# Last layer of a four-layer block: the widenings out of PSUM and their product with the filter's factors move to VectorE

## The chip, the cores and the metric

One core of a Trainium2 chip. The metric is the device time of one execution in microseconds, here the median of three runs.

## The reference

The input x is 8 x 64 x 256 x 256, fp32. Four layers follow one another, each x = x + layer(groupnorm(x)): a spectral convolution, a dilated convolution in four groups, a 7x7 depthwise convolution with mish, and the last layer, which the change touches:

```python
def _L3_conv_ref(x, w_in, w_dw, fft_filter, w_out):
    p = 8
    x = jnp.einsum('bchw,oc->bohw', x, w_in)                  # 64 -> 384 channels
    B, C, H, W = x.shape
    xp = x.reshape(B, C, H // p, p, W // p, p).transpose(0, 1, 2, 4, 3, 5)
    xf = jnp.fft.rfft2(xp) * fft_filter                       # a factor for each channel and frequency
    xp = jnp.fft.irfft2(xf, s=(p, p))
    x = xp.transpose(0, 1, 2, 4, 3, 5).reshape(B, C, H, W)
    x = lax.conv_general_dilated(x, w_dw, window_strides=(1, 1), padding=[(1, 1), (1, 1)], feature_group_count=C)
    x1, x2 = jnp.split(x, 2, axis=1)
    x = jax.nn.gelu(x1, approximate=False) * x2
    return jnp.einsum('bchw,oc->bohw', x, w_out)              # 192 -> 64 channels
```

## The kernel before

The last layer is one function, patch_filter_block (from L1290 on). It works in strips of 8 rows: 32 strips an image, 8 images, 256 strips. A strip is 32 patches of 8x8 pixels. The order of the work is written out by hand: each engine has a function step(ended, conv, made, begun), which is called once a strip and works at four strips at once, in four states: ended = q - 1, conv = q, made = q + 2, begun = q + 3. Loops on the engines run over it, 12 strips to a turn. Engines are tied by semaphores alone.

What happens to a strip, with the engine and the line of the operation:

- normalise (ScalarE, L1665), turn (TensorE transposes, L1507, into ps_y) and turn_copy (ScalarE, L1676, to SBUF);
- transform (TensorE, L1518, into ps_x): 64 pixels to 64 real frequency coefficients; spectrum_copy (ScalarE, L1685);
- project(ps, k, j) (TensorE, L1526): 64 to 384 channels for the patches of half k and group j, for two sets f, into PSUM, frequencies on the partitions. j runs from 0 to 3 and the output alternates between ps_x (even j) and ps_y (odd j), two banks each. So project j + 2 has to wait until the result of j has left PSUM;
- wide_copy (ScalarE, L1695): that result, 128 x 768 elements, to wide[k][:, :, j, :] in SBUF. It counts wide_ready up. "Widening" is this way out of PSUM;
- scale(strip, k) (VectorE, L1813): two products in place, wide[k] times gain, 128 x 1536 elements each; gain holds the filter's factor of each frequency and channel. It counts wide_scaled up;
- invert(ps, k, ct) (TensorE, L1536): frequencies back to pixels, for three tiles of 128 channels, after wide_scaled; grid_copy (ScalarE, L1704) and halo_copies (L1721, L1722) fill the image strip grid[i];
- taps(i, ct) (TensorE, L1549): the 3x3 depthwise convolution of channel tiles 0 and 1, 9 taps, into ps_conv, 9.75 us a tile; then gelu (ScalarE, L1734) and gate (VectorE, L1822: gelu times the other half out of PSUM);
- channel tile 2 goes another way: base (ScalarE, L1745) and 8 tap operations on VectorE (L1832), each waiting for the one before, for two halves h; side_gelu (ScalarE, L1756 to L1759) and multiply (VectorE, L1840);
- output (TensorE, L1560 and L1566) into ps_conv, add_x (VectorE, L1848: plus x, into x_res), and SyncE's store.

TensorE's order in a step: taps(conv, 0); invert(made, k = 0); turn(begun); project(made, k = 1, j = 0 to 3); taps(conv, 1); transform(begun); invert(made, k = 1); output(ended); project(begun, k = 0, j = 0 to 3). ScalarE's wide copies stand at the matching places of its own order: those of k = 1 behind turn_copy, those of k = 0 at the end of the step, behind halo_copies. On VectorE scale(made, 0) opens the step; scale(made, 1) stands behind tap 6 of half 1 of ended; add_x(ended) and tap 4 of half 0 of conv close it.

Of the kernel before, what the change touches and what calls it, by code (L numbers as in the profile page):

```python
# [8 lines left out]
ALU = mybir.AluOpType  # L9
ACT = mybir.ActivationFunctionType  # L10
# [3 lines left out]
P = 128  # L14
# [1265 lines left out]
CIN = 384  # L1280


def patch_filter_block(nc, x, y, consts, w_in, w_dw, filt, w_out, stats_dram, B):
# [9 lines left out]
    NJ = 4  # L1293
    CTS = CIN // P
# [8 lines left out]
    with Stage(nc, "l3") as s:  # L1303
# [31 lines left out]
        y_stored = s.sem("y_stored")  # L1335
        normed_ready = s.sem("normed_ready")
        may_start = s.sem("may_start")
        turned_done = s.sem("turned_done")
        turned_ready = s.sem("turned_ready")
        spectrum_done = s.sem("spectrum_done")  # L1340
        spectrum_ready = s.sem("spectrum_ready")
        wide_done = s.sem("wide_done")
        wide_ready = s.sem("wide_ready")
        wide_scaled = s.sem("wide_scaled")
        grid_done = s.sem("grid_done")
        grid_ready = s.sem("grid_ready")
        halo_ready = s.sem("halo_ready")
# [15 lines left out]
        def number(strip):  # L1363
            return strip[0] * S + strip[1]
# [129 lines left out]
        def _(pe):  # L1494
# [76 lines left out]
            def step(ended, conv, made, begun):  # L1571
# [13 lines left out]
                    go()  # L1585
                    taps(ci, 0)
                if made:
                    pe.wait_ge(wide_scaled, n * 2 + 1)
                    go()
                    invert(ps_x, 0, 0)  # L1590
                    invert(ps_y, 0, 1)
                    pe.wait_ge(grid_ready, n * GRIDS + 1)
                    go()
                    invert(ps_x, 0, 2)
# [20 lines left out]
                    go()  # L1615
                    taps(ci, 1)
                if made:
                    pe.wait_ge(wide_scaled, n * 2 + 2)
                if begun:
                    pe.wait_ge(turned_ready, m + 1)  # L1620
                    go()
# [32 lines left out]
        def _(act):  # L1654
# [24 lines left out]
            def spectrum_copy(strip):  # L1679
                m = number(strip)  # L1680
                act.wait_ge(spectrum_done, (m + 1) * SPECTRUM_TILES)
                if not (isinstance(m, int) and m == 0):
# [2 lines left out]
                nc.scalar.activation(spectrum[:, :, :, :, :].rearrange("p k j a b -> p a (k j) b"),  # L1685
                                     ps_x[:, :, :].rearrange("p a (j b) -> p a j b", b=PX), ACT.Copy
                                     ).then_inc(spectrum_ready, 1)

            def wide_copy(strip, ps, k, j):
                n = number(strip)  # L1690
                act.wait_ge(wide_done, (n * WIDES + k * NJ + j + 1) * WIDE_TILES)
                if j == 0 and not (isinstance(n, int) and n == 0):
                    act.wait_ge(grid_done, ((n - 1) * GRIDS + (k + 1) * CTS) * GRID_TILES)
                nc.scalar.sem_inc(may_start, 1)
                nc.scalar.activation(wide[k][:, :, j, :], ps[:, :, 0:CIN], ACT.Copy).then_inc(wide_ready, 1)  # L1695

            def grid_copy(strip, ps, k, ct):
                n, i = number(strip), strip[2]
# [63 lines left out]
            def step(ended, conv, made, begun):  # L1762
                if begun:
                    normalise(begun)
                if ended:
                    base(ended, 1)
                if conv:
                    gelu(conv, 0)
                if made:
                    grid_copy(made, ps_x, 0, 0)  # L1770
                    grid_copy(made, ps_y, 0, 1)
                    grid_copy(made, ps_x, 0, 2)
                if begun:
                    turn_copy(begun)
                if made:
                    for j in range(NJ):
                        wide_copy(made, ps_y if j % 2 else ps_x, 1, j)
                if ended:
                    side_gelu(ended, 0)
                    side_gelu(ended, 1)  # L1780
                if conv:
                    base(conv, 0)
                    gelu(conv, 1)
                if begun:
                    spectrum_copy(begun)
                if made:
                    grid_copy(made, ps_y, 1, 0)
                    grid_copy(made, ps_x, 1, 1)
                    grid_copy(made, ps_y, 1, 2)
                    halo_copies(made)  # L1790
                if begun:
                    for j in range(NJ):
                        wide_copy(begun, ps_y if j % 2 else ps_x, 0, j)

            steps(act, step)

# [1 line left out]
        def _(dve):  # L1798
# [7 lines left out]
            nc.vector.tensor_copy(gain[:, :], ps_x[:, 0, 0:CIN]).then_inc(setup_ready, 1)  # L1806
            dve.wait_ge(setup_ready, SETUPS)

            def scale(strip, k):
                n = number(strip)  # L1810
                dve.wait_ge(wide_ready, n * WIDES + (k + 1) * NJ)
                for f in range(2):
                    last = nc.vector.tensor_tensor(wide[k][:, f, :, :], wide[k][:, f, :, :],  # L1813
                                                   gain[:, :].unsqueeze(1).broadcast_to([P, NJ, CIN]), ALU.mult)
                last.then_inc(wide_scaled, 1)

            def gate(strip, ct):
                q, i = number(strip), strip[2]
# [30 lines left out]
                                        ).then_inc(y_ready, 1)  # L1849

            def step(ended, conv, made, begun):
                if made:
                    scale(made, 0)
                if ended:
                    for t in range(5, CHAIN):
                        tap(ended, 0, t)
                    for t in range(0, 2):
                        tap(ended, 1, t)
                if conv:
                    gate(conv, 0)  # L1860
                if ended:
                    for t in range(2, 7):
                        tap(ended, 1, t)
                if made:
                    scale(made, 1)
                if ended:
                    tap(ended, 1, 7)
                    multiply(ended, 0)
                    multiply(ended, 1)
                if conv:  # L1870
                    gate(conv, 1)
                    for t in range(0, 4):
                        tap(conv, 0, t)
                if ended:
                    add_x(ended)
                if conv:
                    tap(conv, 0, 4)

# [107 lines left out]
```

## Time and profile before

| | us |
|---|---|
| median of 3 runs | 17348.62 |
| the runs | 17309.0, 17350.78, 17348.62 |
| the profiled execution | 17308.98 |
| its span, first to last instruction | 17307.3 |
| busy: TensorE, VectorE, ScalarE | 14900.0, 11768.9, 8795.1 |

The profile is of one execution. Busy time is the time in which an engine had an instruction running; matmuls are pipelined and their ends are modelled. In the rows, PE is TensorE, PEld its weight loads, DVE VectorE, ACT ScalarE, SPq SyncE's queue. L1526 is line 1526 of the kernel. An arrow "out<-in" names the tile written and the tiles read. A bracket behind a row tells how long the engine was idle before it and what released it; "issue" is a time in which it waited for nothing that the profile shows.

### The profile page before, as it was taken

What the parts mean: (1) busy time and instruction counts of PE and PEld (TensorE: products, weight loads), DVE (VectorE), ACT (ScalarE), POOL (GpSimd) and SP (SyncE); (2) the same over time, 40 slices, a digit from 0 to 9 for tenths busy, and PEclk for the clock granted to TensorE, in tenths of its full rate; (3) what the DMA queues carried; (4) which work ended last, traced back from release to release, by engine and by line L of the source; (5) the groups of instructions that cost most, each with busy time, mean ns of one, the idle gap of its engine ahead of it and who ended that gap; (6) DMA issues with size and microseconds to landing.
All of it is one profiled execution on the core that took longest, in us unless ns stands there. A gap on an engine that the chain in (4) does not pass through costs nothing.

```text
span 17307.3 us, 764719 instructions
## 1 busy us (share of the span) xinstructions
PE 14900.0 (86%) x346258; PEld 9109.0 (53%) x346258; DVE 11768.9 (68%) x12554; ACT 8795.1 (51%) x10416; POOL 143.6 (1%) x155
## 2 busy tenths in 40 slices
PE   9888999876777679898889889888898888888988
PEld 9744566422222255555555555555555555555555
DVE  5588455544444457777777777777777777777777
ACT  1111111266666655555555555555555555555554
POOL 0011000000000000000000000000000000000000
PEclk9899999988888899999999999999999999999999
DMA  6599767655545411111111111111111111111111
GB/s 213 183 330 316 167 167 177 144 107 107 112 106 111 100 35 40 40 40 40 40 40 40 39 37 43 38 40 40 40 40 40 40 40 40 40 39 39 42 38 37
DMA packets 1566913, 1457.12 MB, mean 84 GB/s; under 512 B 639076, under 2 KB 1509044, under 8 KB 1553588
## 3 DMA queue, kind: packets, MB, share of 16 engines
q1 hardware_dynamic: 1528628, 1269.99, 30.2%
q0 software_dynamic: 35072, 138.42, 2.3%
q8 instruction: 2733, 44.78, 1.1%
q14 instruction: 480, 3.93, 0.1%
HBM read 867.04 MB, written 541.08 MB: 81 GB/s over the span
## 4 chain that ended last, share of the span: by engine, by line
PE 49%; ACT 7%; issue 7%; DVE 1%; ACTq 0%; DMA 0%; SPq 0%; DVEq 0%
PE l_ps_conv L1549 29%; PE l_ps_x L1526 4%; PE l_ps_x L1536 4%; PE l_ps_conv L1560 3%; PE l_ps_y L1526 3%; PE l_ps_y L1536 3%; ACT l_wide L1695 2%; ACT l_grid L1704 2%; PE l_ps_conv L1566 2%; ACT l_spectrum L1685 1%; ACT l_gated L1734 1%; ACT l_turned L1676 1%; PE l_ps_y L1507 1%; PE l_ps_x L1518 0%; DVE l_acc L1832 0%
## 5 line engine op out<-in xcount | busy, mean ns | idle before, releaser
L1832 DVE SCALAR_TENSOR_TENSOR l_acc<-l_grid,l_w_dw,l_acc 128x1024 f32<-128x1024 f32 x4096 | 5230.2, 1282 | 91.7
L1549 PE MATMUL l_ps_conv<-l_grid,l_diag 32*32 32x512 f32 x147456 | 5116.5, 601 | 103.3 <-issue 92.8
L1549 PEld LDWEIGHTS l_ps_conv<-l_grid,l_diag 32*32 32x32 f32 x147456 | 2928.3, 103 | 2107.1 <-issue 1061.3
L1813 DVE TENSOR_TENSOR l_wide<-l_wide,l_gain 128x1536 f32<-128x1536 f32 x1024 | 1754.8, 1755 | 1187.4 <-ACT l_wide L1695 1186.4
L1168 PE MATMUL dw_ps<-dw_padded,dw_band 64*64 64x512 f32 x14336 | 1624.2, 608 | 417.7 <-DVE dw_gate L1226 355.7
L1734 ACT ACTIVATE l_gated<-l_ps_conv 128x512 f32<-128x512 f32 x1024 | 556.1, 595 | 2381.8 <-PE l_ps_conv L1549 2286.8
L851 PE MATMUL dil_ps<-dil_normed,dil_taps 64*32 64x512 f32 (+1 forms) x25200 | 1531.6, 595 | 113.4 <-ACT dil_normed L824 95.1
L1168 PEld LDWEIGHTS dw_ps<-dw_padded,dw_band 64*64 64x64 f32 x14336 | 594.5, 137 | 1411.8 <-issue 1406.3
L851 PEld LDWEIGHTS dil_ps<-dil_normed,dil_taps 64*32 64x32 f32 x25200 | 929.9, 106 | 715.0 <-issue 540.2
L1536 PE MATMUL l_ps_x<-l_to_pixel,l_wide 64*64 64x64 f32 x49152 | 979.7, 222 | 336.9 <-issue 127.3
L1822 DVE TENSOR_TENSOR l_gated<-l_gated,l_ps_conv 128x512 f32<-128x512 f32 x1024 | 656.8, 683 | 867.2 <-ACT l_gated L1734 865.6
L1536 PEld LDWEIGHTS l_ps_x<-l_to_pixel,l_wide 64*64 64x64 f32 x49152 | 852.0, 135 | 619.3 <-issue 614.6
L1695 ACT ACTIVATE l_wide<-l_ps_x 128x768 f32<-128x768 f32 x1024 | 830.5, 811 | 678.8 <-PE l_ps_x L1526 672.3
L1536 PE MATMUL l_ps_y<-l_to_pixel,l_wide 64*64 64x64 f32 x49152 | 962.1, 220 | 234.7 <-issue 215.2
L1526 PE MATMUL l_ps_x<-l_w_in,l_spectrum 64*128 64x384 f32 x4096 | 942.9, 531 | 250.8 <-ACT l_wide L1695 171.9
L1704 ACT ACTIVATE l_grid<-l_ps_x 128x512 f32<-128x512 f32 x1536 | 915.5, 657 | 369.0 <-PE l_ps_x L1536 361.0
L1704 ACT ACTIVATE l_grid<-l_ps_y 128x512 f32<-128x512 f32 x1536 | 915.4, 661 | 258.2 <-PE l_ps_y L1536 254.7
L1218 DVE TENSOR_SCALAR dw_gate<-dw_gate 128x1024 f32<-128x1024 f32 (+1 forms) x320 | 197.8, 636 | 1226.5 <-ACT dw_gate L1141 1226.5
L1536 PEld LDWEIGHTS l_ps_y<-l_to_pixel,l_wide 64*64 64x64 f32 x49152 | 855.3, 135 | 286.1 <-issue 280.2
L1526 PE MATMUL l_ps_y<-l_w_in,l_spectrum 64*128 64x384 f32 x4096 | 912.1, 513 | 82.5 <-ACT l_turned L1676 43.6
L824 ACT ACTIVATE dil_normed<-dil_raw,dil_norm_of 128x1024 f32<-128x1024 f32 (+3 forms) x80 | 265.2, 3373 | 1320.5 <-DMA dil_raw<-x 1019.1
L897 DVE SCALAR_TENSOR_TENSOR dil_raw<-dil_ps,dil_bias,dil_raw 128x512 f32<-128x512 f32 x560 | 420.3, 750 | 743.4 <-PE dil_ps L851 743.4
(134 smaller groups left out, 15811.1 us busy)
## 6 DMA issues: line engine op xcount, KB each, us to landing
fwd_x<-in_x SPq DMA_DIRECT2D x128, 1024.0 KB, 7.5
inv_x<-in_x SPq DMA_DIRECT2D x128, 1024.0 KB, 13.8
x<-inv_x POOLq DMA_DIRECT2D x128, 1024.0 KB, 9.2
dw_x<-x SPq DMA_DIRECT2D x512, 256.0 KB, 5.1
l_x_in<-x SPq DMA_DIRECT2D x512, 256.0 KB, 4.9
l_x_res<-x SPq DMA_DIRECT2D x512, 256.0 KB
out_y<-l_x_res SPq DMA_DIRECT2D x512, 256.0 KB, 3.2
x<-dw_x SPq DMA_DIRECT2D x384, 224.0 KB
```

The source lines that it names most:

```text
L851: last = nc.tensor.matmul(ps[m % NPS][32 * j:32 * j + 32, f0 - c0:f1 - c0, :], taps[64 * h:64 * h + 64, g, kw, 32 * j:32 * j + 32], normed ...
L1168: last = nc.tensor.matmul(bank[out:out + HB, d, :, :], band[rows, kw, :], padded[i][rows, v, 2 * d:2 * d + 2, kw:kw + W], start=(kw == 0), ...
L1526: nc.tensor.matmul(ps[:, f, 0:CIN], spectrum[f * C:(f + 1) * C, k, j, :, :].rearrange("p a b -> p (a b)"), w_in_s[f * C:(f + 1) * C, :], s ...
L1536: last = nc.tensor.matmul(ps[h * C:(h + 1) * C, p, at:at + PX], wide[k][p * PX:(p + 1) * PX, f, j, ct * P + h * C:ct * P + (h + 1) * C], t ...
L1549: last = nc.tensor.matmul(ps_conv[jp, g, :, :], diag[gp, ct, t, :], grid[i][gp, ct, 2 * j + kh:2 * j + kh + 2, kw:kw + W], start=(t == 0), ...
L1560: nc.tensor.matmul(ps_conv[e * C:(e + 1) * C, j, 0, :], w_out_s[jp, a, :], gated[i % 2][a // 2][jp, a % 2, e, :], start=(a == 0), stop=False)
L1695: nc.scalar.activation(wide[k][:, :, j, :], ps[:, :, 0:CIN], ACT.Copy).then_inc(wide_ready, 1)
L1704: last = nc.scalar.activation(patches(i, k, ct, p), ps[:, p, :].rearrange("p (j r c) -> p j r c", r=PATCH, c=PATCH), ACT.Copy)
L1734: nc.scalar.activation(gated[i % 2][ct][:, a, :, :], ps_conv[:, a, :, :], ACT.Gelu).then_inc(gelu_ready, 1)
L1813: last = nc.vector.tensor_tensor(wide[k][:, f, :, :], wide[k][:, f, :, :], gain[:, :].unsqueeze(1).broadcast_to([P, NJ, CIN]), ALU.mult)
L1822: last = nc.vector.tensor_tensor(here, here, ps_conv[:, 2 + a, :, :], ALU.mult)
L1832: nc.vector.scalar_tensor_tensor(acc[h][:, :, :], grid[i][:, PTS, h * HR + kh:h * HR + kh + HR, kw:kw + W], w_dw_s[:, PTS, t:t + 1], acc[h ...
```

## The change

The engine that takes the projections out of PSUM is now VectorE, with one tensor product for each: 128 x 768 elements from PSUM times gain, the two sets f in one instruction, written to wide[k]. ScalarE's wide_copy goes, and with it VectorE's scale and the semaphore wide_scaled. TensorE's projections wait for the same counts of wide_ready as before; its inverse transforms wait for the last of the four widenings of their half. A semaphore may_widen takes the place of may_start in front of the new instruction. VectorE's order in a step is written anew: the widenings of k = 1 stand behind tap 5 of half 1 of ended, those of k = 0 behind add_x, and taps and the second gate change places around them.

```diff
-                    pe.wait_ge(wide_scaled, n * 2 + 1)
+                    pe.wait_ge(wide_ready, n * WIDES + NJ)
...
-                    pe.wait_ge(wide_scaled, n * 2 + 2)
+                    pe.wait_ge(wide_ready, n * WIDES + 2 * NJ)
...
-            def wide_copy(strip, ps, k, j):
-                n = number(strip)
-                act.wait_ge(wide_done, (n * WIDES + k * NJ + j + 1) * WIDE_TILES)
-                if j == 0 and not (isinstance(n, int) and n == 0):
-                    act.wait_ge(grid_done, ((n - 1) * GRIDS + (k + 1) * CTS) * GRID_TILES)
-                nc.scalar.sem_inc(may_start, 1)
-                nc.scalar.activation(wide[k][:, :, j, :], ps[:, :, 0:CIN], ACT.Copy).then_inc(wide_ready, 1)
...
-                if made:
-                    for j in range(NJ):
-                        wide_copy(made, ps_y if j % 2 else ps_x, 1, j)
...
-                if begun:
-                    for j in range(NJ):
-                        wide_copy(begun, ps_y if j % 2 else ps_x, 0, j)
...
-            def scale(strip, k):
+            def widen(strip, ps, k, j):
+
                 n = number(strip)
-                dve.wait_ge(wide_ready, n * WIDES + (k + 1) * NJ)
-                for f in range(2):
-                    last = nc.vector.tensor_tensor(wide[k][:, f, :, :], wide[k][:, f, :, :],
-                                                   gain[:, :].unsqueeze(1).broadcast_to([P, NJ, CIN]), ALU.mult)
-                last.then_inc(wide_scaled, 1)
+                dve.wait_ge(wide_done, (n * WIDES + k * NJ + j + 1) * WIDE_TILES)
+                if j == 0 and not (isinstance(n, int) and n == 0):
+                    dve.wait_ge(grid_done, ((n - 1) * GRIDS + (k + 1) * CTS) * GRID_TILES)
+                nc.vector.sem_inc(may_widen, 1)
+                nc.vector.tensor_tensor(wide[k][:, :, j, :], ps[:, :, 0:CIN],
+                                        gain[:, :].unsqueeze(1).broadcast_to([P, 2, CIN]), ALU.mult
+                                        ).then_inc(wide_ready, 1)
...
             def step(ended, conv, made, begun):
-                if made:
-                    scale(made, 0)
                 if ended:
                     for t in range(5, CHAIN):
                         tap(ended, 0, t)
-                    for t in range(0, 2):
+                    for t in range(0, 4):
                         tap(ended, 1, t)
                 if conv:
                     gate(conv, 0)
                 if ended:
-                    for t in range(2, 7):
-                        tap(ended, 1, t)
+                    tap(ended, 1, 4)
+                    tap(ended, 1, 5)
                 if made:
-                    scale(made, 1)
+                    for j in range(NJ):
+                        widen(made, ps_y if j % 2 else ps_x, 1, j)
                 if ended:
+                    tap(ended, 1, 6)
                     tap(ended, 1, 7)
                     multiply(ended, 0)
                     multiply(ended, 1)
                 if conv:
+                    for t in range(0, 3):
+                        tap(conv, 0, t)
                     gate(conv, 1)
-                    for t in range(0, 4):
-                        tap(conv, 0, t)
+                    tap(conv, 0, 3)
                 if ended:
                     add_x(ended)
+                if begun:
+                    for j in range(NJ):
+                        widen(begun, ps_y if j % 2 else ps_x, 0, j)
                 if conv:
                     tap(conv, 0, 4)
```

## Rows read from the trace of the kernel before

**Rows 1.** The page's part 1: busy us, share of the span, instructions, by engine.

```profile
PE 14900.0 (86%) x346258; PEld 9109.0 (53%) x346258; DVE 11768.9 (68%) x12554; ACT 8795.1 (51%) x10416; POOL 143.6 (1%) x155
```

**Rows 2.** The page's part 4: shares of the span in the chain that ended last.

```profile
PE 49%; ACT 7%; issue 7%; DVE 1%; ACTq 0%; DMA 0%; SPq 0%; DVEq 0%
```

**Rows 3.** Busy us (instructions) by engine, clock, DMA share and GB/s, 6400 to 16900.

```profile
6400.00:16900.00 10500.00, 9397.84 (x275987) 5869.10 (x275995) 7955.32 (x6512) 6121.22 (x8200) 0.00 (x0) 0.99 0.18 40
```

**Rows 4.** Waits, 6400 to 16900: who waited for whom, us, times, longest us.

```profile
PE l_ps_y L1536 <- issue: 210.6, 267, 2.0
...
PE l_ps_x L1526 <- ACT l_wide L1695: 159.7, 359, 0.6
PE l_ps_x L1536 <- issue: 118.0, 200, 1.5
...
ACT l_wide L1695 <- PE l_ps_y L1526: 101.4, 254, 0.8
...
PE l_ps_y L1526 <- ACT l_wide L1695: 34.1, 104, 0.4
```

**Rows 5.** Timeline, half 0: start us, us, engine, line, operation, count, idle before.

```profile
10074.99 1.23 DVE L1848 TENSOR_TENSOR l_x_res<-l_ps_conv,l_x_res 128x1024 f32<-128x1024 f32 x1 [3.15 <-PE l_ps_conv L1566]
...
10075.85 0.81 ACT L1695 ACTIVATE l_wide<-l_ps_x 128x768 f32<-128x768 f32 x1 [2.48 <-PE l_ps_x L1526]
10076.13 1.28 DVE L1832 SCALAR_TENSOR_TENSOR l_acc<-l_grid,l_w_dw,l_acc 128x1024 f32<-128x1024 f32 x1
...
10076.55 0.81 ACT L1695 ACTIVATE l_wide<-l_ps_y 128x768 f32<-128x768 f32 x1
...
10076.80 0.92 PE L1526 MATMUL l_ps_x<-l_w_in,l_spectrum 64*128 64x384 f32 x4 [0.57 <-ACT l_wide L1695]
...
10077.52 0.90 PE L1526 MATMUL l_ps_y<-l_w_in,l_spectrum 64*128 64x384 f32 x4
...
10078.35 9.75 PE L1549 MATMUL l_ps_conv<-l_grid,l_diag 32*32 32x512 f32 x288
```

**Rows 6.** Timeline, half 1 in the step that follows rows 5.

```profile
10094.81 0.92 PE L1526 MATMUL l_ps_x<-l_w_in,l_spectrum 64*128 64x384 f32 x4 [0.47 <-ACT l_grid L1704]
...
10095.94 0.81 ACT L1695 ACTIVATE l_wide<-l_ps_x 128x768 f32<-128x768 f32 x1 [0.36 <-PE l_ps_x L1526]
10096.76 0.81 ACT L1695 ACTIVATE l_wide<-l_ps_y 128x768 f32<-128x768 f32 x1
...
10097.72 0.92 PE L1526 MATMUL l_ps_y<-l_w_in,l_spectrum 64*128 64x384 f32 x4
```

**Rows 7.** Instructions of a line: count, duration ns min/median/max, first and last start.

```profile
L1695 ACT ACTIVATE l_wide<-l_ps_x x1024: 790/811/814, 6098.3 to 17194.8; 128x768 f32<-128x768 f32 x171
...
L1813 DVE TENSOR_TENSOR l_wide<-l_wide,l_gain x1024: 1748/1757/1761, 6102.7 to 17198.1; 128x1536 f32<-128x1536 f32 x171
...
L1848 DVE TENSOR_TENSOR l_x_res<-l_ps_conv,l_x_res x256: 1217/1225/1226, 6251.1 to 17301.7; 128x1024 f32<-128x1024 f32 x128
...
L1822 DVE TENSOR_TENSOR l_gated<-l_gated,l_ps_conv x1024: 678/680/691, 6183.9 to 17271.8; 128x512 f32<-128x512 f32 x171
```

**Rows 8.** Timeline: the order around taps, gates and the widenings of half 1.

```profile
10010.05 9.75 PE L1549 MATMUL l_ps_conv<-l_grid,l_diag 32*32 32x512 f32 x288
...
10015.63 2.52 DVE L1840 TENSOR_TENSOR l_product<-l_product,l_acc 64x1024 f32<-64x1024 f32 x2
...
10020.10 1.09 ACT L1734 ACTIVATE l_gated<-l_ps_conv 128x512 f32<-128x512 f32 x2 [1.54 <-PE l_ps_conv L1549]
...
10021.93 5.24 DVE L1832 SCALAR_TENSOR_TENSOR l_acc<-l_grid,l_w_dw,l_acc 128x1024 f32<-128x1024 f32 x4
...
16132.90 1.70 PE L1549 MATMUL l_ps_conv<-l_grid,l_diag 32*32 32x512 f32 x35
...
16149.09 0.81 ACT L1695 ACTIVATE l_wide<-l_ps_x 128x768 f32<-128x768 f32 x1
```

**Rows 9.** Timeline of another layer: a VectorE operation with one source.

```profile
5018.58 0.69 DVE L1218 TENSOR_SCALAR dw_gate<-dw_gate 128x1024 f32<-128x1024 f32 x1 [0.48 <-ACT dw_gate L1141]
```

More of the change, by code:

```diff
@@ L1337, in patch_filter_block @@
         may_start = s.sem("may_start")
+        may_widen = s.sem("may_widen")
         turned_done = s.sem("turned_done")
@@ L1343, in patch_filter_block @@
         wide_ready = s.sem("wide_ready")
-        wide_scaled = s.sem("wide_scaled")
         grid_done = s.sem("grid_done")
```

## The prediction

> **What bounds the kernel now.** I read the page's busy table first: TensorE is busy for 86% of the span, VectorE for 68%, ScalarE for 51% [rows 1]; and the chain that ended last is nearly half TensorE, with ScalarE 7% and VectorE 1% [rows 2]. The change touches only the last layer, so the second view is the stretch from 6400 to 16900 us, all of it last layer: TensorE 9398 of 10500 us (90%), VectorE 76%, ScalarE 58%, granted clock 0.99 [rows 3], which is the 2.4 GHz level nearly throughout. TensorE takes its work in program order and is the bound; what counts is where it idles. The third view is the list of waits. TensorE waits for the widening copies 359 and 104 times, 194 us in that stretch [rows 4]; that is the only wait of TensorE that the edit changes. The time it sits at "issue" in the inverse transforms (211 and 118 us) is nobody's wait [rows 4]. There are 256 strips (L1848 runs 256 times, the first at 6251, the last at 17302 [rows 7]), so a step of the steady state takes 43.3 us, and 0.1 us more per step is 26 us.
>
> The fourth view, the timeline, shows the two places in a step. Half 0 (k = 0) comes at the end: project 0, project 1, then project 2 as soon as copy 0 is out of PSUM, project 3 as soon as copy 1 is out, then 9.75 us of taps [rows 5]. Half 1 is the same pattern in the middle of the step [rows 6]. Call T0 the start of the taps behind half 0 and T1 that of the taps behind half 1.
>
> **What goes at no gain.** ScalarE loses 8 copies of 0.81 us a step [rows 7], 6.5 us of 43.3. VectorE loses 4 products of 1.755 us [rows 7], 7.0 us, and gets 8 widenings. The products give TensorE nothing: they end in the first quarter of the following 9.75 us of taps, and their consumer comes behind these taps. ScalarE gives TensorE nothing either: the copies that TensorE waits for (grid, spectrum, turned) stand in ScalarE's order behind its gelus or behind one another, never behind a widening, and ScalarE is idle when each widening of half 0 becomes possible. So the relief lies beside the path on both engines.
>
> **What a widening costs on VectorE.** No row shows this form. The two products that read PSUM bound it from both sides: 512 elements 0.680 us, 1024 elements 1.225 us [rows 7]. Both are one slope with a fixed part, and the product removed, with 1536 elements from SBUF and the same broadcast factor, lies on it (1.757). The midpoint for 768 is 0.953, and I take 0.955; ScalarE's copy takes 0.811. The next VectorE instruction can start 0.09 before the one in front ends (10076.13 against 10074.99 + 1.23 [rows 5]), so a second widening starts 0.87 behind the first; on ScalarE it is 0.70 (10075.85, 10076.55 [rows 5]). I take the hop to TensorE as unchanged; in the trace it is 0.14 us behind ScalarE (10075.85 + 0.81 to 10076.80 [rows 5]).
>
> The Trainium skill speaks against this change here: "VectorE: DVE Perf Modes", section "The TRN2 errata", gives PSUM to SBUF as 172 + elements cycles of 1.2 GHz on ScalarE and 120 + elements cycles of 0.96 GHz on VectorE. For 768 elements that is an estimate of 783 and 925 ns: ScalarE is the quicker engine to empty PSUM. ScalarE's row here is 811. By the page's pair the difference would be 0.142 in place of 0.144, and the sum would move by under 2 us.
>
> **Half 0: a new wait.** In VectorE's new order the widenings stand behind add_x (L1848). add_x is released by the last output product and starts at 10074.99 for 1.23 us [rows 5]. ScalarE began copy 0 at 10075.85 while add_x still ran. VectorE can begin at 10076.13 at the earliest, where its tap begins now [rows 5]. That is 0.28 later. It happens in every step, as the last output product always stands just ahead of the projections in TensorE's order.
> - widening 0 ends 0.28 + 0.145 = 0.425 later, and project 2 with it;
> - widening 1 starts 0.87 instead of 0.70 behind, and takes 0.145 longer: 0.28 + 0.16 + 0.145 = 0.585 later (0.16 for the starts, rounded down from 0.17), and project 3 with it (now at 10077.52, 0.16 behind the end of copy 1 [rows 5]);
> - the taps start 0.83 behind project 3, as now [rows 5].
> So T0 moves by 0.585 us. The 253 steps that have both add_x and widenings give 253 x 0.585 = 148 us.
>
> **Half 1: only the longer instruction.** Copy 0 waits for project 0 (10094.81, copy at 10095.94), copy 1 follows 0.82 behind, when project 1 is also just out [rows 6]. On VectorE: +0.145 from the second instruction's length, and up to 0.05 where its start would come 0.87 behind the first. Where copy 1 waits for project 1 (254 times over both halves, 101 us [rows 4]) only the 0.145 is left. Mean 0.16: 256 x 0.16 = 41 us. In some strips copy 0 stands behind the turn copy on ScalarE (16149.09 [rows 8]) and would start sooner on VectorE, but project 3 hangs on widening 1, so nothing comes of it.
>
> **Is VectorE there in time?** Its load goes from 32.8 to 32.8 - 7.0 + 8 x 0.955 = 33.4 us of 43.3. Widening 3 of half 0 ends at T0 + 1.2. Then come 8 taps at 1.31 (four in 5.24 [rows 8]), the first gate and 2 taps: 10 x 1.31 + 1.28 = 14.4. VectorE is free at T0 + 15.6 at worst, and needs no wait at the gate, since the gelus start at taps + 10.05 (10010.05, 10020.10 [rows 8]) and end at + 11.1 while VectorE arrives at + 11.7. The first widening of half 1 is wanted at T0 + 17.6 in the strip of rows 5 and 6, and at T0 + 16.19 in about the quickest strip (16132.90 to 16149.09 [rows 8]). So the slack is 0.6 to 2.0 us. Behind half 1 the order is 2 taps, 2 multiplies of 2.52 us together [rows 8], 3 taps: from T1 + 1.2 to about T1 + 10.3, and the second gate's gelu is ready at T1 + 10.7. The waits put into VectorE's queue there hold back only taps and multiplies; their readers (side gelus, base, output) have microseconds to spare. add_x stays where it was, so SyncE's stores and loads move only with the strip.
>
> **Sum.** 148 + 41 = 189 us. Against the profiled execution (17308.98 us, span 17307.3) that is 17498; against the median of the three runs, 17348.6, it is 17538. I forecast 17535, since two of three runs lie at the upper figure. With the neighbouring rows as the ends of a widening's cost: at 0.68, project 2 of half 0 is still 0.15 late and project 3 can't close up on it (they are 0.72 apart now), so half 0 is +0.15 and half 1 -0.13, in all +5 us; at 1.225, half 0 is 0.28 + 0.44 + 0.415 = +1.13 and half 1 about +0.6, in all +440 (17749 to 17789). The slope between three rows makes either end far; within 0.03 of 0.955 the sum is 189 plus or minus 23.
>
> **Rivals.**
> - *The wait is paid back (no change).* TensorE has about 330 us of "issue" idle in its inverse transforms alone [rows 4]. If three quarters of the added wait let the instruction supply get ahead and came back there, the result would be within 50 us: 17309 to 17399 by either base. Against it: the new waits stand directly ahead of 9.75 us of taps, and no issue idle of that size stands between them and the taps; the supply gets ahead in the taps anyway. Chance 0.11.
> - *VectorE is late for half 1 (slower still).* The first widening of half 1 stands behind 10 taps and a gate with 0.6 to 2.0 us to spare. If taps or gate ran 3 us late, 1 to 2 us a step would fall on TensorE: 189 + 256 x 1 = 445, so 17754 to 17794. From 0.6 us of lateness it begins to count. Nothing in the trace makes them late. Chance 0.07.
> - *The product out of PSUM is quick (faster).* One row of VectorE shows two elements a cycle: 1024 in 0.69 us, an operation with one source [rows 9]. If the widening ran at that rate it would take 0.55 us. Half 1 would gain 0.26 a step; half 0 would still start 0.28 late and end at +0.02: -67 + 5 = -62 us, 17247 to 17287. It decides below about 0.67 us, where the sum changes its sign. Both products with a PSUM source run at the slow rate [rows 7]. Chance 0.04.
>
> On the third, the Trainium skill, same page, section "The perf-mode tier table", caps a product of two tensors in fp32, and any product with a PSUM operand, at one element a cycle: by it that rival is out.
>
> **How the numbers follow.** Forecast 0.78 and late VectorE 0.07, both slower: 0.85. Paid back 0.11, which is no change, within 0.3% (about what a measurement of this kernel can tell from no change). Quick product 0.04: faster by over 0.3%. The range leaves out the faster case, most of the no-change case and the late VectorE: 17430 to 17690.
>
> **What would show it.** In the profile after: widenings on VectorE of 0.95 us, the first starting 1.14 behind add_x's start; TensorE's wait for them up from 194 to about 370 us in such a stretch; a step of 44.0 us; ScalarE near 43%; VectorE at 76%; the clock at 0.99; issue idle unchanged. Wrong would be: a widening under 0.7 us; a VectorE that reaches half 1 late (its idle time before the first widening of half 1 gone in many strips); or issue idle down by more than 100 us.

## The result, and the profile after

The changed kernel takes 17456.1 us (median of 4, 17447.41 to 17471.43) against 17343.0 for the kernel before in the same comparison: ratio 1.0070, 95% interval 1.0053 to 1.0087. That is +113 us by the medians and +121 by the ratio. The direction was forecast, and the time lies inside the range; the sum of +189 us was too high. The profiled execution took 17447.41 us, 138 more than the one of before.

The same stretch as [rows 3], by engine (TensorE, its weight loads, VectorE, ScalarE, GpSimd), then clock, DMA share, GB/s:

```profile
6400.00:16900.00 10500.00, 9306.12 (x272438) 5806.34 (x272410) 7962.62 (x7383) 4553.84 (x6190) 0.00 (x0) 0.99 0.18 39
```

TensorE is less busy by 92 us in the same time, ScalarE fell from 58% to 43%, VectorE stayed at 76% and the clock at 0.99. So the change costs idle time of TensorE, and the waits in that stretch (who waited for whom, us in total, times, longest) say for whom:

```profile
PE l_ps_x L1526 <- DVE l_wide L1802: 314.2, 405, 1.0
...
PE l_ps_y L1536 <- issue: 182.5, 219, 2.0
...
PE l_ps_x L1536 <- issue: 103.6, 180, 1.1
...
PE l_ps_y L1526 <- DVE l_wide L1802: 22.0, 71, 0.4
```

The wait for the widenings rose from 194 [rows 4] to 336 us, where about 370 was expected. The issue idle of the inverse transforms, which was expected to stay, fell from 329 [rows 4] to 286 us. Half 0 in the timeline, to be laid beside [rows 5]:

```profile
10036.08 0.92 PE L1526 MATMUL l_ps_x<-l_w_in,l_spectrum 64*128 64x384 f32 x4
10036.41 1.23 DVE L1837 TENSOR_TENSOR l_x_res<-l_ps_conv,l_x_res 128x1024 f32<-128x1024 f32 x1 [6.98 <-PE l_ps_conv L1566]
...
10037.55 0.95 DVE L1802 TENSOR_TENSOR l_wide<-l_ps_x,l_gain 128x768 f32<-128x768 f32 x1
...
10038.42 0.95 DVE L1802 TENSOR_TENSOR l_wide<-l_ps_y,l_gain 128x768 f32<-128x768 f32 x1
...
10038.65 0.92 PE L1526 MATMUL l_ps_x<-l_w_in,l_spectrum 64*128 64x384 f32 x4 [1.00 <-DVE l_wide L1802]
...
10040.36 9.75 PE L1549 MATMUL l_ps_conv<-l_grid,l_diag 32*32 32x512 f32 x288
```

add_x (L1837) starts 0.33 us behind project 0 and the first widening 1.14 behind add_x, with no idle between: it waits for its engine, not for TensorE. TensorE idles 1.00 us ahead of project 2, where it idled 0.57 [rows 5]. The new instruction takes what the slope gave, 0.95 us (ns min/median/max):

```profile
L1802 DVE TENSOR_TENSOR l_wide<-l_ps_x,l_gain x1024: 945/957/960, 6108.7 to 17333.5; 128x768 f32<-128x768 f32 x171
```

To see where a step grew I cut the timeline of each profile at TensorE's first matmul of each phase and took the mean over the 252 whole steps (246 or more in each kernel below). The kernel before has 43.51 us a step, the changed one 44.08. Each column but the last two is the time between two such starts; "project 0 to taps" is half 0's. They give 256 steps' worth of the difference from before, in us:

| kernel | project 0 to taps | first taps | invert half 0 | turn | project half 1 | second taps, transform, invert half 1, output | sum |
|---|---|---|---|---|---|---|---|
| changed | +145 | -16 | -26 | +7 | +44 | -6 | +148 |
| half0_vector | +145 | +4 | -42 | +11 | -15 | -15 | +88 |
| half1_vector | +1 | +27 | -11 | -1 | +72 | -6 | +82 |
| extra_copy | +97 | -4 | -36 | +7 | -10 | +1 | +56 |
| small_add | +82 | -22 | -70 | +1 | +45 | +1 | +37 |
| plain_copy | +146 | -9 | -35 | +6 | +41 | -4 | +144 |
| split_half1 | +6 | +32 | -32 | +2 | -17 | +2 | -7 |
| less_traffic | -15 | -114 | -153 | +35 | -34 | -18 | -299 |
| less_traffic_extra | +91 | -108 | -155 | +31 | -34 | -1 | -176 |
| moved_load | -9 | +1 | -93 | +7 | -10 | +57 | -46 |
| changed_moved_load | +146 | -52 | -135 | +19 | +28 | +57 | +63 |
| split_moved_load | +7 | +18 | -103 | +7 | -36 | +67 | -40 |
| add_between | +169 | -53 | +149 | +5 | +72 | -10 | +331 |

The kernels were timed in four groups, the kernels of each on one chip beside before, whose median was 17343, 17307, 17323 and 17375 us in them. The only profile of before is of the first group (17309 us, its fastest). The ratios below, against before in the same group, tell by how much a kernel moved; the table tells which phase moved. Its sums lie within 30 us of the ratios in the first three groups. In the fourth (the last four rows) they lie 44 to 75 us above them, since before took 17375 us there; those four rows are safer against one another than against before.

### The profile page after: what moved, and what is told of

It is laid out like the page before. It is cut to its first block and busy times, and to the rows that moved or that the text cites. A ratio compares the mean times of both kernels' runs of the same rounds, so it can differ in the third digit from the quotient of the medians.

```text
span 17445.7 us, 763746 instructions
## 1 busy us (share of the span) xinstructions
PE 14929.6 (86%) x346258; PEld 9017.1 (52%) x346258; DVE 11886.3 (68%) x13578; ACT 7195.1 (41%) x8368; POOL 143.8 (1%) x155
## 5 line engine op out<-in xcount | busy, mean ns | idle before, releaser
L1802 DVE TENSOR_TENSOR l_wide<-l_ps_x,l_gain 128x768 f32<-128x768 f32 x1024 | 977.8, 955 | 736.4 <-PE l_ps_x L1526 734.6
L1837 DVE TENSOR_TENSOR l_x_res<-l_ps_conv,l_x_res 128x1024 f32<-128x1024 f32 x256 | 313.5, 1225 | 1612.0 <-PE l_ps_conv L1566 916.4
L851 PEld LDWEIGHTS dil_ps<-dil_normed,dil_taps 64*32 64x32 f32 x25200 | 836.5, 106 | 815.2 <-issue 687.5
L1802 DVE TENSOR_TENSOR l_wide<-l_ps_y,l_gain 128x768 f32<-128x768 f32 x1024 | 972.3, 950 | 45.3 <-PE l_ps_y L1526 43.0
```

The costliest lines, as they stand in the source:

```text
L851: last = nc.tensor.matmul(ps[m % NPS][32 * j:32 * j + 32, f0 - c0:f1 - c0, :], taps[64 * h:64 * h + 64, g, kw, 32 * j:32 * j + 32], normed ...
L1802: nc.vector.tensor_tensor(wide[k][:, :, j, :], ps[:, :, 0:CIN], gain[:, :].unsqueeze(1).broadcast_to([P, 2, CIN]), ALU.mult).then_inc(wide ...
L1837: nc.vector.tensor_tensor(x_res[:, :, :], ps_conv[:, :, 0, :], x_res[:, :, :], ALU.add).then_inc(y_ready, 1)
```

## The experiments

Theory 1 (mine before the result): the cost is half 0's queue behind add_x plus the longer instruction, and it is paid in full: none of it comes back as less issue idle. Its rival: the longer instruction alone, in both halves alike. What the profile had shown against theory 1, the smaller issue idle, gave a second pair. S: TensorE's instruction supply gets ahead during any wait. D: the supply competes with the DMAs of the strip, which are tied to add_x and not to the taps, so that later taps and inverse transforms leave more of the traffic behind them. Each diff below is against the kernel that the text names, and "..." marks what is left out.

**half0_vector**: the changed kernel with half 1 as before (diff against the changed kernel: the widenings go, scale(made, 1) stands behind tap 6, ScalarE copies half 1 again).

```diff
-                if made:
-                    for j in range(NJ):
-                        widen(made, ps_y if j % 2 else ps_x, 1, j)
...
+                if made:
+                    scale(made, 1)
```

> Only the widenings of half 0 (end of the step, behind add_x) are on VectorE; half 1 is as before (ScalarE's copies, product in SBUF). Theory: the cost of the change sits in half 0, because add_x stands ahead of the first widening: the stretch from project 0 to the taps grows by 0.57 us a step (145 us in 256 steps), half 1 does not move, some 10 us are gained back in the first steps and up to 40 us of issue idle. So +95 to +140 us against before. Rival (the longer instruction is what costs, in both halves alike): half of the change's +138 us, that is +70. Rival (VectorE's queue as a whole is late): any arrangement with add_x ahead costs the full +138 us or more.

Measured: ratio 1.0055 (1.0038 to 1.0072), +95 us. Project 0 to taps +145 us, to the microsecond as in the changed kernel; the other half does not grow. The rival's +70 is out for this half. The inverse transforms behind the taps are 42 us shorter.

**half1_vector**: the other way round (diff against the changed kernel: scale(made, 0) opens VectorE's step, ScalarE copies half 0 again).

```diff
+                if made:
+                    scale(made, 0)
...
-                if begun:
-                    for j in range(NJ):
-                        widen(begun, ps_y if j % 2 else ps_x, 0, j)
```

> Only the widenings of half 1 (middle of the step, in VectorE's idle time) are on VectorE; half 0 is as before. Theory: the stretch from project 0 to the taps of half 1 grows by 0.16 us a step (41 us), the stretch of half 0 does not move; less about 8 us in the first steps: +20 to +45 us against before. Rival (the longer instruction alone costs, in both halves alike): +70 us.

Measured: 1.0044 (1.0027 to 1.0061), +76 us, a miss. The rival's figure of +70 came out, but not by its cause: half 0 did not grow (+1), and half 1 grew by 72 us, not 41. In 109 of 252 steps the first widening of half 1 found VectorE still at work, in the changed kernel in none of 252: here the two products of half 0 (3.43 us) still stand ahead of the 10 taps. The stretch from project 0 to the taps of half 1 is 4.37 us in these late steps and 4.13 in the others (the changed kernel has 4.12), so lateness makes 25 of the 72 us. The prediction's rival "VectorE is late" is real, and this hybrid lives in it; so does split_half1 below.

**extra_copy**: the kernel before with a wait of its own making (diff against before).

```diff
                 nc.scalar.sem_inc(may_start, 1)
+                if k == 0 and j == 0:
+                    nc.scalar.activation(spare[:, :], w_in_s[:, 0:384], ACT.Copy)
                 nc.scalar.activation(wide[k][:, :, j, :], ps[:, :, 0:CIN], ACT.Copy).then_inc(wide_ready, 1)
```

> The kernel before with one more ScalarE copy (128x384, SBUF to SBUF, into a spare tile) between the wait and copy 0 of half 0. It imitates the late start of the first widening without moving anything between engines. Theory (waits of TensorE at the projections are not paid back): half 0 grows by the start-to-start time of the extra copy, about 0.42 us a step, and the whole by 108 us; issue idle in the inverse transforms stays as in before (about 330 us in the stretch from 6400 to 16900 us). Rival (the instruction supply gets ahead in the wait): issue idle falls by 30 to 50 us and the whole grows by 60 to 80 us only.

Measured: 1.0037 (1.0022 to 1.0051), +64 us; project 0 to taps +97, invert half 0 -36. About a third of the wait comes back, though nothing changed engine. So the expected +108 is a miss, and both figures of the rival came out (+60 to 80 us, issue idle down by 30 to 50). Theory 1's "paid in full" falls; the waits show where:

```profile
PE l_ps_y L1537 <- issue: 183.4, 231, 2.0
...
PE l_ps_x L1537 <- issue: 114.3, 199, 1.4
```

Issue idle of the inverse transforms is 298 us against 329 [rows 4].

**less_traffic** and **less_traffic_extra**: which of S and D (diff against before). The store's cut is shown; the two loads are cut to one row in the same way from the sixth strip on. The kernels leave out most of the input and the output, so the values they work on differ too, and the DMA packets of the whole kernel fall with the bytes, from 1566913 to 920897 (less_traffic).

```diff
-                sp.dma_start(rows_of(y, b, q, e), x_res[e * C:(e + 1) * C, :, :])
+                sp.dma_start(rows_of(y, b, q, e)[:, 0:1], x_res[e * C:(e + 1) * C, 0:1, :])
```

> The kernel before, but the last layer's loads of x (for the input and for the sum) and its stores move one row of each block only (from the sixth strip on), so the DMAs are as many and a fraction of the bytes; its output lacks the rest. Question: why was a wait ahead of the taps partly paid back in the inverse transforms behind them (project 0 to taps +97 us, issue idle of the inverse transforms of half 0 down by 36 us with the extra copy)? Theory D: there TensorE's instruction supply shares the DMA engines with the strip's loads, which are tied to add_x and not to the taps, so later taps leave more of them behind: without the bytes the issue idle of the inverse transforms falls from 342 us to under 250 us, and the whole by 60 to 120 us. Theory S (the supply simply gets ahead during a wait): issue idle stays within 20 us of before, and the whole within 20 us.

> The kernel less_traffic with the extra ScalarE copy ahead of copy 0 of half 0; it leaves out the same bytes. Theory D: with no bytes to collide with, the wait is paid in full: 90 to 105 us above less_traffic. Theory S: 50 to 70 us above it, as with the full traffic.

Measured: less_traffic 0.9835 (0.9818 to 0.9851), -286 us, far more than I had put on it; less_traffic_extra 0.9892 (0.9876 to 0.9909), 109 us (of medians) above less_traffic. The phases: first taps -114, invert half 0 -153; with the extra copy on top project 0 to taps grows by 106 and nothing comes back (invert half 0 4.17 and 4.16 us a step). The same stretch as [rows 3], then the waits of less_traffic:

```profile
6400.00:16900.00 10500.00, 9547.05 (x283660) 6061.02 (x283659) 8167.30 (x6695) 6291.36 (x8429) 0.00 (x0) 1.00 0.05 12
```

```profile
PE l_ps_y L1546 <- issue: 136.8, 173, 1.9
...
PE l_ps_x L1546 <- issue: 57.2, 144, 1.1
PE l_ps_conv L1559 <- issue: 51.3, 21, 3.4
```

In before the taps' issue idle is:

```profile
PE l_ps_conv L1549 <- issue: 92.1, 74, 4.6
```

Issue idle of the inverse transforms is 194 us against 329, nearly all of the difference in half 0 (over the whole steps 46 us against 176; half 1 150 against 166). The traffic costs time, as D has it. The clock explains little: the granted clock of the stretch is 0.995 against 0.993, worth some 20 us. But these two kernels alone do not put S out, for a supply that is no longer short has nothing to catch up with. small_add and add_between below decide that.

**small_add**: the changed kernel with a short add_x (diff against the changed kernel; most of the sum is left out).

```diff
-                nc.vector.tensor_tensor(x_res[:, :, :], ps_conv[:, :, 0, :], x_res[:, :, :], ALU.add
+                nc.vector.tensor_tensor(x_res[:, :, 0:16], ps_conv[:, :, 0, 0:16], x_res[:, :, 0:16], ALU.add
...
```

> The changed kernel with add_x on 64 of its 1024 elements (the rest of the sum is left out), so it holds VectorE about 0.2 us instead of 1.23. Theory (half 0 pays because add_x stands ahead of widening 0): widening 0 then starts when project 0 is out, and only the longer instruction and the longer hop are left: project 0 to taps 4.0 us instead of 4.27, +80 to +90 us over before in that stretch instead of +145, the whole 50 to 70 us below the changed kernel. Rival (add_x does not matter, the widenings' own length does): as the changed kernel within 15 us.

Measured: 1.0011 (1.0001 to 1.0020), so some 100 us below the changed kernel, not 50 to 70. Project 0 to taps came as worked out, +82 against +145. The rest is as D has it: with a short add_x the store and the loads start 0.8 us earlier against the taps, and invert half 0 is 44 us shorter than in the changed kernel. S asks for the opposite: a shorter wait ahead of the taps should leave longer inverse transforms.

**plain_copy**: the changed kernel without the factors (diff against the changed kernel).

```diff
-                nc.vector.tensor_tensor(wide[k][:, :, j, :], ps[:, :, 0:CIN],
-                                        gain[:, :].unsqueeze(1).broadcast_to([P, 2, CIN]), ALU.mult
-                                        ).then_inc(wide_ready, 1)
+                nc.vector.tensor_copy(wide[k][:, :, j, :], ps[:, :, 0:CIN]).then_inc(wide_ready, 1)
```

> The changed kernel with the widening as a plain copy out of PSUM on VectorE; the filter's factors are left out. Theory: an instruction that reads PSUM takes one element a cycle whether it multiplies or not, 0.95 us, and the whole stays as the changed kernel within 20 us: the product costs nothing. Rival (a single source runs at two elements a cycle, as an operation from SBUF in another layer does): 0.55 us, project 0 to taps back near 3.8 us, the whole 100 to 170 us below the changed kernel.

Measured: 1.0067 (1.0051 to 1.0084), as the changed kernel. The group of its copies out of ps_x, 6400 to 16900 (busy us, mean ns, idle before):

```profile
L1802 DVE COPY l_wide<-l_ps_x 128x768 f32<-128x768 f32 x953 | 910.3, 955 | 621.2 <-PE l_ps_x L1526 619.6
```

955 ns with and without the product: the factor costs nothing, and a plain copy out of PSUM is no quicker either. So the quick-product rival is out in both forms. Whether the read from PSUM or something else holds it at this rate, no run tells.

**split_half1**: half 1 shared by two engines; set 0 gets one product of 128x1536 in SBUF afterwards (diff against before; VectorE's order between the gates is that of the changed kernel).

```diff
+                nc.scalar.activation(wide[1][:, 0, j, :], ps[:, 0, 0:CIN], ACT.Copy).then_inc(side_wide, 1)
...
+                nc.vector.tensor_tensor(wide[k][:, 1, j, :], ps[:, 1, 0:CIN], gain[:, :], ALU.mult
+                                        ).then_inc(wide_ready, 1)
```

> Half 0 as before. In half 1 each widening is shared: ScalarE copies set f = 0 (128x384) while VectorE takes set f = 1 out with the product (128x384); VectorE multiplies ScalarE's part in SBUF afterwards (one product of 128x1536). Theory: what counts is how soon a pair of banks is free again; a shared widening takes about 0.55 us in place of 0.81, so the stretch from project 0 to the taps of half 1 shrinks by 0.2 to 0.26 us a step: -50 to -75 us against before, faster than both kernels. Rival (TensorE itself sets the pace of the projections): no change, 0 to -15 us.

Measured: 1.0004 (0.9994 to 1.0013), no gain: a miss, and the rival's "no change" came out. The timeline:

```profile
10006.12 2.60 DVE L1862 SCALAR_TENSOR_TENSOR l_acc<-l_grid,l_w_dw,l_acc 128x1024 f32<-128x1024 f32 x2
...
10008.07 0.49 ACT L1708 ACTIVATE l_wide<-l_ps_x 128x384 f32<-128x384 f32 x1 [0.37 <-PE l_ps_x L1529]
10008.64 0.55 DVE L1829 TENSOR_TENSOR l_wide<-l_ps_x,l_gain 128x384 f32<-128x384 f32 x1
```

ScalarE takes its half at once; VectorE comes 0.57 us later, straight from its taps. The shared widening is short (0.49 and 0.55 us), but in 124 of 252 steps VectorE isn't there in time.

**moved_load** and **changed_moved_load**: use of D. The same edit is made to before and to the changed kernel.

```diff
-                    sp.wait_ge(normed_ready, n + 4)
+                    sp.wait_ge(wide_done, (n + 4) * (WIDES * WIDE_TILES))
```

> The kernel before with one wait changed: SyncE issues the input load of strip n + 5 when the projections of half 1 are done (start of the second taps) and not as soon as SyncE gets to it (6 us into the first taps, so that it lands in the inverse transforms of half 0). Theory D (these bytes hold up TensorE's instruction supply where it runs fastest): a good part of what less_traffic gained in the inverse transforms (153 us there, 290 us in all) comes back: -80 to -180 us against before, and issue idle of the inverse transforms from 329 to under 260 us in the stretch from 6400 to 16900 us. Rival (the gain of less_traffic came from the bytes wherever they are): within 20 us of before.

> The changed kernel with the same moved load. Theory D: with no load to collide with, the change's new waits are paid nearly in full: 170 to 200 us above moved_load, where the change costs about 120 us over before with the load in its old place. Rival: the same 120 us as without the move.

Measured: moved_load 0.9948 (0.9935 to 0.9962), -90 us: faster than both kernels. Its waits:

```profile
PE l_ps_y L1536 <- issue: 199.5, 243, 2.1
...
PE l_ps_x L1536 <- issue: 67.5, 135, 1.2
```

267 us against 329, a little over the 260 expected; invert half 0 lost 93 us and 57 came up behind the second taps' start, where the load now lands. (Against the before of the table these make -46 in all, against -90 by the ratio.) changed_moved_load is at 0.9996 (0.9987 to 1.0005), 83 us above moved_load, not 170 to 200: a miss. The terms of the change are all there, project 0 to taps +155 and half 1 +38 over moved_load, 193 together; but first taps and invert half 0 gave back 53 and 42. The store and the load for the sum still lie beside the first taps, and they too move away when the taps start late; that this is what gave the 95 us back is argued, since no run moves them alone. Only less_traffic_extra, where all three transfers are small, pays its wait in full.

**split_moved_load**: the shared half 1 with VectorE's order set right, on top of moved_load (diff against before; only VectorE's order is shown, the sharing is as in split_half1).

```diff
-                    for t in range(0, 2):
+                    for t in range(0, 4):
                         tap(ended, 1, t)
                 if conv:
                     gate(conv, 0)
+                if made:
+                    for j in range(NJ):
+                        widen(made, ps_y if j % 2 else ps_x, 1, j)
+                    side_scale(made)
                 if ended:
-                    for t in range(2, 7):
+                    for t in range(4, CHAIN):
                         tap(ended, 1, t)
-                if made:
-                    scale(made, 1)
```

> moved_load with half 1 shared between ScalarE (set f = 0) and VectorE (set f = 1, with the product), and VectorE's order changed so that it reaches half 1 in time: in split_half1 it was late in many steps, as the products of half 0 stood ahead of 10 taps. Theory: 0.2 to 0.25 us a step less in the projections of half 1: 40 to 65 us below moved_load. Rival (TensorE sets the pace there, or VectorE is late again): within 20 us of moved_load.

Measured: 0.9944 (0.9931 to 0.9958), as moved_load: a miss, and the rival's "within 20 us" came out. VectorE is now in time in every step. Half 1 lost 26 us more than in moved_load, half of what was expected, and invert half 1 took 37 back. Why it did is open: no run tells contention with the moved load from other causes.

**add_between**: the changed kernel with add_x behind widening 1 (diff against the changed kernel).

```diff
                 if begun:
-                    for j in range(NJ):
+                    for j in range(2):
                         widen(begun, ps_y if j % 2 else ps_x, 0, j)
+                if ended:
+                    add_x(ended)
+                if begun:
+                    for j in range(2, NJ):
+                        widen(begun, ps_y if j % 2 else ps_x, 0, j)
```

> The changed kernel with VectorE's order at the end of a step changed: widening 0, widening 1, add_x, widening 2, widening 3. Theory: it does not help, since the taps that follow wait for add_x as well (it frees their PSUM): project 2 comes 0.28 us sooner, but add_x ends 0.87 + 0.87 + 1.14 us behind the first widening's start, that is about 4.2 us behind project 0, and the taps start 4.25 to 4.35 us behind project 0, as in the changed kernel (4.27): within 25 us of it. Rival (only the projections count): the taps start 0.28 us sooner, 70 us below the changed kernel.

Measured: 1.0147 (1.0132 to 1.0163), +256 us, the largest miss. Project 0 to taps came as worked out: +169 against +145, with the taps now released by add_x. What the expectation left out is the inverse transforms behind the taps:

```profile
10045.04 9.74 PE L1549 MATMUL l_ps_conv<-l_grid,l_diag 32*32 32x512 f32 x288 [0.31 <-DVE l_x_res L1837]
...
10049.01 1.47 SPq L1437 DMA_DIRECT2D l_x_res<-x  x2
...
10050.83 1.38 SPq L1432 DMA_DIRECT2D l_x_in<-x  x2
...
10054.71 1.31 PE L1536 MATMUL l_ps_x<-l_to_pixel,l_wide 64*64 64x64 f32 x64
```

```profile
PE l_ps_y L1536 <- issue: 271.5, 253, 2.6
...
PE l_ps_x L1536 <- issue: 150.9, 206, 2.1
```

A later add_x pushes store and loads back: the input load is issued a few us before the inverse transforms, and their issue idle rises from 286 to 422 us. It is D from the other side, and it puts S out: here the wait ahead of the taps is longer than in the changed kernel, and the inverse transforms behind them are 174 us longer, not shorter. A lower granted clock in the stretch (0.990 against 0.994) can account for at most 40 us of that. In order of the place of the input load (median, end of its issue behind T0, the start of the first taps, from SyncE's rows of each timeline) and the mean length of invert half 0:

| kernel | input load issued at, us behind T0 | invert half 0, us |
|---|---|---|
| less_traffic, less_traffic_extra (few bytes) | 4.1, 3.8 | 4.17, 4.16 |
| small_add | 4.1 | 4.49 |
| changed | 4.9 | 4.67 |
| half0_vector | 4.9 | 4.60 |
| extra_copy | 5.1 | 4.63 |
| split_half1 | 5.6 | 4.64 |
| half1_vector | 5.6 | 4.73 |
| before | 5.6 | 4.77 |
| add_between | 8.3 | 5.35 |
| moved_load (behind the inverse transforms) | 21.9 | 4.40 |
| split_moved_load (the same) | 21.9 | 4.36 |
| changed_moved_load (the same) | 21.5 | 4.24 |

The order holds in the large, not row by row: kernels whose load stands at the same place differ by up to 0.16 us.

## Why the prediction was right, and where it was off

- *Half 0, 148 us.* Measured 145, in the changed kernel and in half0_vector alone. The queue behind add_x, the 0.95 us instruction, the 0.87 us distance came out as worked out from rows of before.
- *Half 1, 41 us.* +44 against before, but +59 against half0_vector, whose half 1 is untouched and whose half 0 is that of the changed kernel. The hop from TensorE to the widening is 1.17 us from the start of project 0 on VectorE, against 1.12 on ScalarE (medians of 252 steps), and up to 0.1 longer for the second. "I take the hop as unchanged" was the small error; only the hop towards TensorE, 0.14, was right.
- *Is VectorE there in time.* Yes in the changed kernel: no first widening of half 1 without idle time before it. half1_vector and split_half1 show the price where the slack worked out here is gone.
- *Issue idle unchanged.* This step failed: a payback was put at nothing in the sum. Issue idle fell by 43 us, and taps and inverse transforms of half 0 gave back 42 us. I weighed "the wait is paid back" and refused it because 9.75 us of taps lie between the wait and the dense matmuls. That reason speaks against S, and S is out (small_add, add_between). But the phases are not tied by TensorE alone: SyncE's store and loads hang on add_x, so a wait between add_x and the taps moves the taps away from the traffic. The sentence "SyncE's stores and loads move only with the strip" was where it should have been seen.
- *The first steps.* Not in the sum at all. From the first transpose to the first add_x it takes 144.3 us, 161.2 before: that is -17 us, -10 in half0_vector and -7 in half1_vector. In the first steps there are no taps, so the products in SBUF should have stood on the path (VectorE's 3.43 us, then TensorE); this cause is argued. Their cover was named, but not what happens where it is missing.
- So 189 - 42 - 17 is 130; the profile says +138, 10 of it in front of the last layer, where nothing was changed, and the medians +113. The time lies near the lower end of the range for that reason.
- *A step of 44.0 us.* Measured 44.08, by luck: it grew by 0.58, not 0.74, and from 43.51 in whole steps, not from 43.3. The 43.3 is a mean over all strips, with the short steps at both ends.
- *The figures of the Trainium skill.* The estimate of 925 ns for VectorE from its table ("VectorE: DVE Perf Modes", section "The TRN2 errata") is 3% under the measured 955. Its cap of one element a cycle for a product of two tensors (same page, section "The perf-mode tier table") agrees with the rows: 512 elements more cost 0.545 us [rows 7], and the rival that it speaks against did not come. plain_copy shows the same 955 ns for a plain fp32 copy out of PSUM.

## What to carry to other kernels

Before an evacuation of PSUM goes to another engine, look at what stands ahead of it in that engine's order and when that is released: an instruction that becomes ready just ahead of the evacuation is a wait in every round, whatever the load says. Follow each moved wait to the DMAs as well, since they may be tied to another event than the work beside them. In this kernel one load cost more beside the 64x64 inverse transforms than beside the second taps and what follows (93 us gone, 57 come), and the taps did not carry traffic for nothing either (-114 us without it). And cost the first rounds by themselves, where the cover of the steady state is missing.

## What the hardware showed that I had not expected

TensorE's instruction supply and the strip's own DMAs meet. The DMA engines are busy for only 0.18 of the time [rows 3], yet a cut in the bytes of the last layer's transfers took 286 us off, 1.65% of the kernel, with no data wait of TensorE on a load anywhere in the waits. Of it 177 us came out of time put down to "issue" in the stretch (538 to 361 us over all lines of TensorE); most of the rest is in the first taps, whose busy rows got shorter. Moving one 512 KB load (two transfers of 256 KB) from 5.6 us into the first taps, from where it lands about as the inverse transforms begin, to the start of the second taps, one changed wait, took off 90 us.

What "issue" is here can be read further in the traces. The page counts packets of kind "instruction" (packets, MB, share of 16 engines):

```profile
q8 instruction: 2733, 44.78, 1.1%
```

They are 16 KB each, and in the stretch of before there is one for 249 instructions of TensorE. Of the 467 issue waits of the inverse transforms there, 464 end 1.1 to 1.7 us behind the end of such a packet; of all TensorE's matmuls 13% start so, and of its waits for other engines 3%. In every run's profile it is 99% or more of these issue waits. So TensorE waits there for its next block of instructions. The packets themselves do not take longer with traffic (mean 1.08 us in before and in less_traffic, 1.10 in add_between); in add_between the last one ahead of such a wait starts later, 4.4 us behind the one before it (median) against 4.0 in before. Why it starts later, no run tells, nor which of the store and the two loads costs most, nor whether their bytes or their number of packets does.
